# All small stores of the block inverse issued by SyncE, none by ScalarE

## What was changed

In the attention steps ScalarE issued the stores of quarters 2 and 3 of CP and of V, and SyncE those of quarters 0 and 1. Now SyncE issues all four of each, in the same order as before, and ScalarE none. ScalarE's functions for it, with their waits, are gone.

```diff
@@ scalar
-            def store_blocks(b, quads):
-                act.wait_ge(S_["CP"], CPS * (b + 1))
-                if b >= 2:
-                    act.wait_ge(S_["a_in"], 16 * (b - 1))
-                for q in quads:
-                    r = slice(q * B32, (q + 1) * B32)
-                    dst = a_dram[b % 2, q * NCH:(q + 1) * NCH, :, :].rearrange("c s t -> s c t")
-                    act.dma_start(dst, CP[r, b % 2, :, r]).then_inc(S_["a_out"], 16)
-
-            def store_inverse(b, parts):
-                act.wait_ge(S_["solve_step"], SOLVES * (b + 1))
-                if b >= 2:
-                    act.wait_ge(S_["vt_in"], 64 * (b - 1))
-                for u in parts:
-                    act.dma_start(v_dram[b % 2, :, u::SPLIT, :], V[u::SPLIT, b % 2, :, :]).then_inc(S_["v_out"], 16)
...
                 if turned:
                     put_z(st, 0)
-                if now:
-                    store_blocks(st, (2, 3))
-                if turned:
-                    store_inverse(st - 1, (2, 3))
-
                 if turned and ahead:
                     silu(st - 1, "v1")
@@ sync
                 if now:
-                    store_blocks(st, (0, 1))
-                if turned:
-                    store_inverse(st - 1, (0, 1))
+                    store_blocks(st, (0, 1, 2, 3))
+                if turned:
+                    store_inverse(st - 1, (0, 1, 2, 3))
 
                 if now:
                     load_blocks(st)
```

## The program it belongs to

```python
xn = layernorm(x)                                  # x: 1 x 2048 x 512
q, k, v = split(silu(causal_conv(xn @ W_qkv, 4 taps)))
z, beta = xn @ W_z, sigmoid(xn @ W_b)
g = -exp(A_log) * softplus(xn @ W_a + dt_bias)
q, k = l2norm(q) * 128**-0.5, l2norm(k)
for t in range(2048):                              # for each of 16 heads, S is 128 x 128
    S = S * exp(g[t])
    S = S + k[t] (v[t] - k[t]^T S)^T * beta[t]
    o[t] = q[t]^T S
s = (rmsnorm(o) * norm_weight * silu(z)) @ W_out
w, sel = the two best of 8 experts for all tokens
f = sum over sel: w * (gelu(xn @ w1 + b1) @ w2 + b2)
out = x + s * silu(f)
```

## The kernel as it stood

| what | value |
| --- | --- |
| median of 3 runs | 2030.08 us (2029.11 to 2033.3) |
| profiled execution | 2028.57 us, span 2026.8 us |
| TensorE matmul busy | 1956.5 us (97%) |
| VectorE busy | 1318.2 us (65%) |
| ScalarE busy | 915.3 us (45%) |
| GpSimd busy | 851.1 us (42%) |
| DMAs of CP to DRAM, 32 KB each | 68 by SyncE, 60 by ScalarE |
| DMAs of V to DRAM, 32 KB each | 66 by SyncE, 62 by ScalarE |

### Profiler output for the unedited kernel

The page is one execution under the profiler, slowest core; times in us unless marked ns, Lnnn a source line. Parts: engine busy times, 40 slices in busy tenths (PEclk is TensorE's granted clock), DMA queues, the critical chain, the costliest instruction groups (busy, mean ns, idle before and its releaser), DMA issues.

```text
span 2026.8 us, 39342 instructions
## 1 busy us (share of the span) xinstructions
PE 1956.5 (97%) x13642; PEld 1663.8 (82%) x13642; DVE 1318.2 (65%) x2953; ACT 915.3 (45%) x2571; POOL 851.1 (42%) x2221
## 2 busy tenths in 40 slices
PE   5789999999999999999999899999999999999999
PEld 3578888888888888888888788888888888887887
DVE  6777878787878787777876445555555444447442
ACT  4565656465655556555655522222323232324211
POOL 2466767676766676666767310001112011111111
PEclk8999999999999999999999999999999999999999
DMA  4133443544354534444433224333443534303441
GB/s 133 45 84 93 94 99 83 95 82 98 85 109 81 97 83 99 87 98 87 98 80 90 77 60 93 83 84 73 99 90 71 116 83 95 94 4 129 149 156 63
DMA packets 386870, 183.21 MB, mean 90 GB/s; under 512 B 249328, under 2 KB 367984, under 8 KB 384624
## 3 DMA queue, kind: packets, MB, share of 16 engines
q1 hardware_dynamic: 353488, 176.68, 36.9%
q10 hardware_dynamic: 33184, 4.01, 1.3%
HBM read 134.21 MB, written 46.40 MB: 89 GB/s over the span
## 4 chain that ended last, share of the span: by engine, by line
PE 63%; issue 12%; POOL 11%; DVE 6%; DMA 5%; ACT 1%; SPq 1%; ACTq 1%; POOLq 0%; DVEq 0%
PE bank L352 16%; PE bank L354 16%; PE bank L353 16%; POOL V L1808 4%; POOL prod L1806 4%; PE bank L588 2%; PE bank L599 2%; DMA VT<-v_dram 2%; PE bank L615 2%; PE bank L567 2%; PE bank L486 2%; PE bank L577 1%; POOL y_out L1862 1%; DMA A_in<-a_dram 1%; DMA decb<-dec_dram 1%
## 5 line engine op out<-in xcount | busy, mean ns | idle before, releaser
L1806 POOL TENSOR_TENSOR prod<-A_in,V 128x60 f32<-128x60 f32 (+24 forms) x992 | 301.9, 304 | 248.0 <-DMA A_in<-a_dram 177.6
L1808 POOL TENSOR_TENSOR V<-V,prod 128x60 f32<-128x60 f32 (+24 forms) x992 | 312.5, 315 | 77.7
L1138 ACT ACTIVATE hid<-bank,bias 128x512 f32<-128x512 f32 x128 | 88.3, 690 | 455.2 <-PE bank L354 453.4
L1852 POOL TENSOR_TENSOR ffn_w_lo<-ffn_raw,ffn_w_hi 128x1024 fp32r<-128x1024 f32 x32 | 77.9, 2437 | 468.8 <-ACT ffn_w_hi L1128 464.8
L1592 DVE TENSOR_TENSOR h_lo<-hid,h_hi 128x512 fp32r<-128x512 f32 x128 | 91.2, 713 | 265.7 <-ACT h_hi L1145 265.7
L1606 DVE SCALAR_TENSOR_TENSOR gate_acc<-bank,rw,gate_acc 128x512 f32<-128x512 f32 x240 | 177.5, 748 | 58.8 <-PE bank L354 58.8
L352 PE MATMUL bank<-ffn_w_hi,h_hi 128*128 128x512 f32 x512 | 199.3, 389 | 1.2 <-DVE h_lo L1592 1.0
L352 PE MATMUL bank<-xn_hi,ffn_w_hi 128*128 128x512 f32 x512 | 200.3, 391 | 0.0
L354 PE MATMUL bank<-xn_hi,ffn_w_lo 128*128 128x512 f32 x512 | 199.3, 389 | 0.0
L353 PE MATMUL bank<-xn_lo,ffn_w_hi 128*128 128x512 f32 x512 | 199.2, 389 | 0.0
L354 PE MATMUL bank<-ffn_w_hi,h_lo 128*128 128x512 f32 x512 | 199.2, 389 | 0.0
(11 more groups left out here) (226 smaller groups left out, 5058.5 us busy)
## 6 DMA issues: line engine op xcount, KB each, us to landing
E<-eg_dram SPq DMA_DIRECT2D x64, 256.0 KB, 6.4
A_in<-a_dram SPq DMA_DIRECT2D x32, 512.0 KB, 3.9
og_dram<-og SPq DMA_DIRECT2D x64, 256.0 KB, 2.2
ffn_raw<-w SPq DMA_DIRECT2D x32, 512.0 KB, 4.0
og_x<-og_dram SPq DMA_DIRECT2D x256, 64.0 KB, 2.6
ogT_dram<-og_y SPq DMA_DIRECT2D x64, 256.0 KB, 2.4
og_in<-ogT_dram SPq DMA_DIRECT2D x16, 1024.0 KB, 5.2
decb<-dec_dram SPq DMA_DIRECT2D x120, 128.0 KB, 4.1
```

The lines of the kernel that those rows point to most:

```text
L1138: act.activation(hid[:, i % 2, :], bank[i % 4][:, :], ACT.Gelu_apprx_tanh, bias=bias1[:, k, f * NF + ft:f * NF + ft + 1]).then_inc(S_["gel ...
L1806: pool.tensor_tensor(prod[:, 0:m, 0:n], column, V[:, vb, 0:m, j:j + 1].to_broadcast([P, m, n]), MUL).then_inc(S_["product"], 1)
L1808: pool.tensor_tensor(V[:, vb, 0:m, j + 1:B32], V[:, vb, 0:m, j + 1:B32], prod[:, 0:m, 0:n], ADD).then_inc(S_["solve_step"], 1)
L1852: pool.tensor_tensor(fw[m, "lo", n % 2][:, :], raw[:, i % 2, :], fw[m, "hi", n % 2][:, :].bitcast(f32), SUB).then_inc(S_["ffn_lo"], 1)
```

## Measured

Change in run time: +1.4%.

| | before | after |
| --- | --- | --- |
| median | 2029.59 us (4 runs) | 2055.18 us (4 runs) |
| ratio | | 1.0145 (95% interval 1.0128 to 1.0162) |
| span of the profiled execution | 2026.8 us | 2051.4 us |

The kernel is slower by 1.45%. In time that ratio is 29 us; the two medians themselves lie 25.6 us apart. Forecast were 9 us.

What follows compares the result with a forecast made beforehand. It took GpSimd's closed loop through A_in to bind in steps without spare time: 12 x 1.3 = 16 us added, some 7 us regained from TensorE's waits for U, so about 9 us slower, 2039 us, range 2023 to 2058 us.

Steps and rivals of the forecast that it cites:

- The loop on GpSimd and its 1.3 us: GpSimd's attention loop: four stores of V take 2.54 us, two take 1.22 us, so A_in starts about 1.3 us later.
- The block stores are free: In SyncE's queue, the two added block stores, about 0.8 us, mostly fit in the gap before the stores of V.
- The spare time in the loop: GpSimd's wait for ms, 34.6 us in 19 steps, covers the 1.3 us there; the other 12 steps add 16 us.
- What TensorE regains from ScalarE: TensorE's wait for ScalarE's U, 11.9 us in all, shrinks as ScalarE loses four issues a step; some 7 us credited.
- The other loads in the queue: Everything behind A_in in SyncE's queue also starts about 1.3 us later; no separate cost was given.

## Afterwards

### Why the prediction had the direction and missed the size

The main cause, outright: SyncE issues four stores of V instead of two between the end of GpSimd's solve of one block and the load of A_in, the matrices of the next block, that the next solve waits for. GpSimd's closed loop of solve, issues and load gets longer by it. GpSimd's wait for A_in went from 169.3 to 204.3 us in 31 steps, and the period of a step from 33.16 to 33.96 us. With all stores still issued by SyncE and only the load of A_in put ahead of the stores of V, the ratio to the kernel before was 1.0037 instead of 1.0145: about 22 of the 29 us were that load's place in the queue (20 of 25.6 us by the medians).

- **The loop on GpSimd and its 1.3 us.** The prediction read that A_in would start about 1.3 us later, from 2.54 us for four stores against 1.22 us for two. Right: from the start of GpSimd's wait, at the end of the solve, to the issue it was 1.18 us before and 2.48 us after.
- **The block stores are free.** It had them fit ahead of the end of the solve. Right: with only the four block stores moved to SyncE the kernel took 2030.8 us, a ratio of 1.001 (0.9994 to 1.0026); with only the stores of V moved it took 2053.85 us, 1.0109 (1.0073 to 1.0145). Their issues end before the solve does or a few tenths of a microsecond behind it, and so moved the issue of A_in by some 0.15 us. They are not free in every order: with A_in issued ahead of the stores of V, it was issued 1.02 us behind the start of GpSimd's wait with all stores by SyncE, 0.53 us with half of them by ScalarE.
- **The spare time in the loop.** This is a term that was mis-sized. The prediction took 12 steps without a wait for ms, a result of VectorE that GpSimd needs, to cost 1.3 us each, 16 us, and the 19 steps with such a wait, 34.6 us in all, to cover theirs, 24 us of 40. Measured: that wait fell only from 34.6 to 19.0 us, so it took up 15.6 us, against 35.0 us more of waiting for A_in; 19.4 us net. Two reasons show in the traces. Of the 34.6 us, 8.6 us in 2 waits came after the last load of A_in, where the loop is over and they can cover nothing; within the loop the wait was 26.0 us in 17 steps and fell to 12.9 us in 9. And it is spread unevenly, so that the average of 1.8 us a step hid steps with less than 1.3 us to give: in at least 6 of the 17 it was 1.01 us or less. Nor is it a fixed slack, as it depends on VectorE, whose own waits the same change moves: with the load of A_in put ahead of the stores of V and all stores by SyncE, it was 56.2 us. That the loop set part of the period even before the change shows from the other side: with the stores split as before and A_in issued ahead of two stores of V, the kernel took 2017.28 us, faster than before by 0.52%.
- **What TensorE regains from ScalarE.** The prediction set 7 of 11.9 us of TensorE's waits for ScalarE's U against the loss. This step failed: no gain shows. The wait for U did fall, from 11.9 to 0.6 us, but waits for VectorE came in its place, for R from 7.4 to 16.0 us and for S from none among the longer rows to 14.5 us, and TensorE's busy time between 200 and 1000 us fell by 17.9 us. Even with the load of A_in issued as early as before and ScalarE free of all stores, the kernel was not faster than before (a ratio of 1.0037), though the late loads of E and VT are in that figure too. Of the 51.6 us that ScalarE's own stores had held it before one silu, a part turned into waiting for VectorE's convolution at the same silu, 67.1 to 95.3 us.
- **The other loads in the queue.** The prediction said that everything behind A_in moves too, and gave it no price. VectorE's wait for the load of E rose from 20.0 to 72.8 us and that for VT, the turned V, from 11.0 to 27.0 us. When A_in alone was put back in its old place, E and VT were issued later still than after the change, and only 7.5 us were left of the loss (4 to 11 us by the interval). What these divide into, late E, late VT or the rest of the change, was not measured and stays open. That late loads of E and VT are not the main cause is shown by that run, and with both loads of E issued by ScalarE, E's wait down to 1.9 us and A_in later, the kernel took 2077.93 us.

So of the 29 us, against the 9 us forecast, A_in has about 22 and what stands behind it in the queue, with whatever else the change does, the other 7. The difference of 20 us is the credit of 7 us that did not come, the 16 us that should have been 22, and the 7 us to which the sum gave no price. The forecast named the right loop and the right delay; it missed in how much of the delay the loop could take up and in what would be regained.

The Trainium skill, DMA: Bandwidth & Descriptors, § Issuing engines are not separate DMA queues, says that initiating DMAs on several engines saves only the sequencer's time to initiate them, which is usually small relative to the DMA itself. What it calls the saving is what the trace shows to be lost here: 1.3 us of issue a step. It was not small beside the DMA: a store of V lands 1.9 us after its issue, and four of them take 2.54 us to issue.

### What to carry to other kernels

Look in the queue for what stands between the end of one producer and the load that its next round waits for; each issue there comes in every round of the loop (1.3 us more of it made each step 0.81 us longer here), while issues that end before the producer does cost nothing that could be measured (a ratio of 1.001). Put that load first, and what it does not depend on behind it, as the kernel with the split stores and A_in first did for 10.6 us. Do not take a wait elsewhere in the loop as slack until it is known that it lies inside the loop, in which rounds it stands, and that the engine waited for is not delayed by the same queue; and test both signs of a change of the load's place, which shows whether the loop binds.

### What the runs showed of the hardware

- The issue of a store of V (32 KB, from every fourth partition) took about 0.6 us of SyncE's time (median 0.61 us after), one of CP (32 KB, 32 partitions) about 0.45 us (median 0.451 us). Two queues issue side by side: in the kernel before, SyncE's two stores of V started at 857.77 us and took 1.17 us while ScalarE's two started at 857.78 us and took 1.45 us. Four by SyncE alone took 2.54 us.
- The load of A_in (512 KB) placed behind two others of 256 KB in the same queue landed 10.1 us after its issue, 3.9 us when it stood in front of them, though it was issued only about 1 us later. Its place in the queue cost much more than the issues.
- Loads of E on ScalarE's queue, issued at the time of the block stores, held those stores back, so that SyncE waited 47.0 us in 29 steps for them to land, against 2.3 us in 2 steps. The median from issue to landing of a block store was 5.7 us there, 1.6 us in the kernel after. Another queue did not shield the small stores from the large loads.
